# Node mixing on normalised rows kept in place, and kept turned rows in the second layer

**Trace summary.** One profiled execution on the slowest core, in us unless ns is written; L12 is line 12 of the kernel. 1 busy time (PEld: TensorE's weight loads), 2 busy tenths in 40 slices (PEclk: granted clock), 3 DMA queues, 4 the chain that ended last, 5 costly groups with the idle time before them and its releaser, 6 DMA issues. The chain is left out here.

```text
span 2456.8 us, 41814 instructions
## 1 busy us (share of the span) xinstructions
PE 2072.0 (84%) x12304; PEld 1725.5 (70%) x12305; DVE 1410.0 (57%) x2977; ACT 612.4 (25%) x2012; POOL 967.8 (39%) x842
## 2 busy tenths in 40 slices
PE   5497778997988888887149999995898949999997
PEld 3395557885666666665149999995455749999997
DVE  7964344442888888887853333332774464555553
ACT  0032113332222222222213333331343311111111
POOL 0231111222777777775423444442001134444443
PEclk9597778998999999999559999998998759999999
DMA  7910000002332323233261222222700422222221
GB/s 212 140 40 17 16 16 15 20 22 55 53 59 51 58 50 58 51 59 24 67 200 32 32 38 33 38 34 59 229 0 0 127 78 34 34 33 33 33 34 17
DMA packets 210383, 135.15 MB, mean 55 GB/s; under 512 B 140729, under 2 KB 189974, under 8 KB 210199
## 3 DMA queue, kind: packets, MB, share of 16 engines
q1 hardware_dynamic: 160192, 81.55, 13.2%
q0 software_dynamic: 40576, 52.03, 12.7%
q10 hardware_dynamic: 9558, 0.90, 0.3%
HBM read 91.19 MB, written 45.09 MB: 55 GB/s over the span
## 5 line engine op out<-in xcount | busy, mean ns | idle before, releaser
L1042 POOL DMA_INDIRECT D_hg<-table,D_pay x440 | 418.6, 951 | 138.7 <-issue 121.3
L1138 PE MATMUL bank<-D_val,D_hot 128*125 128x325 f32 x880 | 282.6, 444 | 6.1 <-DVE D_val L1082 3.0
L592 POOL DMA_INDIRECT slots<-A_sorted,A_dest_i x104 | 102.9, 989 | 445.2 <-DVE A_sorted L319 419.2
L1824 PEld LDWEIGHTS bank<-E_xT,E_w 128*128 128x128 f32 x2240 | 261.6, 194 | 2.8
L1824 PE MATMUL bank<-E_xT,E_w 128*128 128x128 f32 x2240 | 261.8, 277 | 0.0
L1092 DVE TENSOR_TENSOR G_agg<-G_agg,bank 125x325 f32 x440 | 215.3, 489 | 39.4 <-DVE G_agg L1092 23.3
L1645 POOL DMA_INDIRECT out_dram<-E_y,M_place x56 | 133.2, 2378 | 225.1 <-DVE E_y L1871 118.3
L1704 PEld LDWEIGHTS bank<-E_xT,E_w 128*128 128x128 f32 x1792 | 210.7, 193 | 2.8
L1704 PE MATMUL bank<-E_xT,E_w 128*128 128x128 f32 x1792 | 210.9, 276 | 0.0
L1645 POOL DMA_INDIRECT sums<-E_y,M_place x56 | 119.1, 2127 | 223.6 <-DVE E_y L1743 113.2
L1717 PE MATMUL bank<-M_w_out,E_hT 128*128 x896 | 202.8, 379 | 1.2 <-DVE E_y L1743 1.2
(11 more groups left out here) (397 smaller groups left out, 3465.3 us busy)
## 6 DMA issues: line engine op xcount, KB each, us to landing
W_w_in<-in_L_ffn_w_T SPq DMA_DIRECT2D x32, 341.0 KB
W_w_in<-in_L_ffn_W_T SPq DMA_DIRECT2D x16, 512.0 KB
M_w_out<-in_L_ffn_W_T SPq DMA_DIRECT2D x8, 1024.0 KB
slots<-A_work SPq DMA_DIRECT2D x8, 935.0 KB, 10.1
D_pay<-slots SPq DMA_DIRECT2D x110, 68.0 KB, 2.1
D_hg<-table,D_pay POOLq DMA_INDIRECT x440, 2.5
A_pay<-in_edge_attr SPq DMA_DIRECT2D x16, 400.0 KB, 5.7
xn_rows<-R_xn SPq DMA_DIRECT2D x10, 560.0 KB
```

The source lines that it names most:

```text
L1042: gp.indirect_dma_start(hg[:, b, j, :], None, g["table"], bass.IndirectOffsetOnAxis(ap=pay[:, b, j, AT + 1:PAY].bitcast(I32), axis=0)).the ...
L1138: pe.matmul(bank[4 + j][0:P, 0:VW], hot[:, b % VR, j, :], val[:, b % VR, j, :], start=True, stop=True).then_inc(s_main, 1)
L1824: pe.matmul(out, w13[:, b, c, part, m * 128:(m + 1) * 128], xT[:, b, c, :], start=c == 0, stop=c == 1)
```

**Old kernel.**

| | us |
|---|---|
| median of 3 runs (2452.82 to 2459.19) | 2458.22 |
| profiled execution, its own time | 2458.47 |
| its span | 2456.8 |
| TensorE busy with matmuls | 2072.0 (84%) |
| VectorE busy | 1410.0 (57%) |
| GpSimd busy | 967.8 (39%) |
| ScalarE busy | 612.4 (25%) |
| `attend`, start of the first and of the last addition of x1 | 223.7, 362.4 |
| `gat_finish`, VectorE, 5 divisions of 125x1280 (start 1164.7) | 14.6 |
| `gat_finish`, GpSimd, 5 additions of the bias (start 1166.3) | 19.3 |
| `gat_finish`, VectorE, one 125x1280 addition at 1179.2, and one at 1197.2 | 3.91, 1.47 |
| `l1_keys_values`, TensorE idle before its first transpose (at 1724.6) | 28.9 |

**Task.**

```python
def _L0_mix_ref(x, w_qkv, b_qkv, norm_g, norm_b, w_fc1, b_fc1, w_fc2, b_fc2):   # x is xn, 3125 x 256
    qkv = (x @ w_qkv + b_qkv)                  # 4 heads of 64; k is scaled
    attn = softmax(einsum('bhnd,bhne->bhde', k, v))      # 64 x 64 for each head, over all nodes
    xf = einsum('bhde,bhne->bhnd', attn, q)
    x = x + xf
    h = _layernorm(x, norm_g, norm_b)
    return x + gelu(h @ w_fc1 + b_fc1) @ w_fc2 + b_fc2

def _L1_mix_ref(x, w_qkv, w_out, b_out):
    k, v = instance_norm(k), instance_norm(v)  # over the 64 columns of a head, 8 heads
    dots = einsum('bhnd,bhne->bhde', k, v)
    out = einsum('bhnd,bhde->bhne', q, dots) / N
    return out @ w_out.T + b_out

def _L1_gnn_ref(x, edge_index, edge_attr, ...):
    node_feat = relu(x @ W_down.T + b_down)
    node_time_feat = segment_sum(relu(edge_attr @ W_time.T + b_time), src) / max(counts, 1)
    return x + relu(concat(node_feat, node_time_feat) @ W_fusion.T + b_fusion) @ W_up.T + b_up

xn = _layernorm(x)
x = x + _L0_gnn_ref(xn, ...) + _L0_mix_ref(xn, ...)      # graph attention: elu(heads + b)
x = x + _L0_ffn_ref(_layernorm(x), ...)
xn = _layernorm(x)
x = x + _L1_gnn_ref(xn, ...) + _L1_mix_ref(xn, ...)
x = x + _L1_ffn_ref(_layernorm(x), ...)
```

**Patch.** In `front`, the normalised rows of all 25 tiles are written once, by `body`, into the buffer that later holds x1, with a column of ones behind each tile. `attend` transposes from there, with no new normalisation; the identity matrix is accumulated into the folded matrix on TensorE, so that the product already holds the residual, and VectorE adds only the folded bias, which comes as 128 equal rows. The bias products of one row on TensorE are gone from `attend` and `mlp`; in `mlp` VectorE adds a broadcast bias to x instead. The statistics of x1 are taken one tile behind in `attend` and no longer after it. Four sort groups move from `mlp` into the fold. Several TensorE loops are written out.

In `gat_finish` the division and the bias become 100 instructions of 64 columns on VectorE, and the additions on GpSimd go (that of the time bias moves to GpSimd in `l1_keys_values`). In `l1_keys_values` the weights of the output are loaded after the first node tiles, the keys' weights are centred ahead of the values', and the transposed normalised rows of all tiles are kept. `l1_update` reads them: it neither normalises nor transposes x, the identity is in its matrix `c1`, and GpSimd adds the bias straight to x.

```diff
@@ -437,7 +439,7 @@
     attr = a["edge_attr_32"][0:EP * EM, :].rearrange("(p c) f -> p c f", c=EM)
     attr_rest = a["edge_attr_32"][EP * EM:E, :]
     slots_pf = g["slots"][0:SLOT * ET, :].rearrange("(p t) f -> p (t f)", p=SLOT)
-    BODY_AT, ATTEND_AT, MLP_AT = 12, 38, 64
+    BODY_AT, FOLD_AT, ATTEND_AT, MLP_AT = 12, 38, 42, 68
...
@@ -688,9 +690,10 @@
                           bank[7][:, 448:448 + 4 * NH].rearrange("p (k f) -> p k f", k=2)).then_inc(s_waT, 1)
             v.wait_ge(s_rstd, 1)
 
+            v.memset(x1[:, :, D:D + 1], 1.0)
+
             def normalise(t, b):
-                wait_count(v, s_tr, t - 1)
-                v.tensor_scalar(xn[:, b, 0:D], tile_of(g["x"], t), tile_of(g["mv"], t)[:, 0:1],
+                v.tensor_scalar(tile_of(x1, t)[:, 0:D], tile_of(g["x"], t), tile_of(g["mv"], t)[:, 0:1],
                                 g["rstd"][:, bass.ds(t, 1)], ALU.subtract, ALU.mult).then_inc(s_xn, 1)
 
...
             normalise(0, 0)
             over_tiles(v, body, T, 4)
             sort_step(BODY_AT + T + 2, 1)
+            sort_step(FOLD_AT + 2, 0)
+            v.tensor_copy(bqw[:, :, :], bq[:, :].unsqueeze(2).broadcast_to([128, KC, 128])).then_inc(s_c0b, 1)
...
                             ALU.subtract).then_inc(s_fold, 1)
+            sort_step(FOLD_AT + 3, 1)
             v.wait_ge(s_fold, 7)
...
-            def attend_in(t, b):
-                wait_count(v, s_b_tr, t - 1)
-                wait_count(v, s_b_x1, t - 1)
-                v.tensor_scalar(xn[:, b, 0:D], tile_of(g["x"], t), tile_of(g["mv"], t)[:, 0:1],
-                                g["rstd"][:, bass.ds(t, 1)], ALU.subtract, ALU.mult).then_inc(s_b_xn, 1)
+            sort_step(ATTEND_AT, 0)
+            sort_step(ATTEND_AT + 1, 1)
+            v.wait_ge(s_fold_pe, 6)
+            v.tensor_copy(c0b[:, :], bank[7][:, 0:D]).then_inc(s_c0b, 1)
+            v.wait_ge(s_c0b, 2)
+
+            def row_stats(t):
+                v.wait_ge(s_b_x1, t + 1)
+                v.bn_stats(tile_of(stats, t), tile_of(x1, t)[:, 0:D]).then_inc(s_b_st, 1)
 
             def attend(t, b):
-                if not at_last(t):
-                    attend_in(t + 1, 1 - b)
                 sort_step(t + ATTEND_AT + 2, b)
+                if inside(t - 1, T):
+                    row_stats(t - 1)
                 v.wait_ge(s_b_mm, t + 1)
-                v.wait_ge(s_b_xn, t + 1)
-                v.tensor_tensor(tile_of(x1, t), ps_h[b][0:P, 0:D], xn[:, b, 0:D], ALU.add).then_inc(s_b_x1, 1)
-            attend_in(0, 0)
+                v.tensor_tensor(tile_of(x1, t)[:, 0:D], ps_h[b][0:P, 0:D], c0b[0:P, :], ALU.add).then_inc(s_b_x1, 1)
             over_tiles(v, attend)
+            row_stats(T - 1)
             sort_step(ATTEND_AT + T + 2, 1)
-            v.wait_ge(s_b_x1, T)
-            layer_stats(v, x1, stats, mv1, rstd1, s_b_st, s_m_var)
+            v.wait_ge(s_b_st, T)
+            close_stats(v, stats, mv1, rstd1, s_b_st, T, s_m_var)
             v.wait_ge(s_m_rstd, 1)
 
 
             def mlp_in(t, b):
                 wait_count(v, s_m_tr, t - 1)
-                v.tensor_scalar(xn[:, b, 0:D], tile_of(x1, t), tile_of(mv1, t)[:, 0:1],
+                v.tensor_scalar(xn[:, b, :], tile_of(x1, t)[:, 0:D], tile_of(mv1, t)[:, 0:1],
                                 rstd1[:, bass.ds(t, 1)], ALU.subtract, ALU.mult).then_inc(s_m_xn, 1)
 
             def mlp_out(t, b):
-                v.tensor_tensor(tile_of(g["x"], t), tile_of(g["x"], t), tile_of(x1, t), ALU.add).then_inc(s_m_out, 1)
+                v.tensor_tensor(tile_of(g["x"], t), tile_of(g["x"], t), tile_of(x1, t)[:, 0:D], ALU.add).then_inc(s_m_sum, 1)
                 if inside(t + 2, T):
                     mlp_in(t + 2, b)
+                v.wait_ge(s_m_sum, t + 1)
+                v.tensor_tensor(tile_of(g["x"], t), tile_of(g["x"], t), fb2[:, :], ALU.add).then_inc(s_m_out, 1)
                 if inside(t, SORT_T - 1):
                     sort_step(t * 2 + MLP_AT + 2, 0)
...
@@ -792,9 +803,9 @@
                 pe.wait_ge(s_xn, t + 1)
                 wait_count(pe, s_xT, t)
                 for c in range(KC):
-                    pe.transpose(ps_t[b][:, c * 128:c * 128 + P], xn[:, b, c * 128:(c + 1) * 128], g["ident"][0:P, 0:P])
+                    pe.transpose(ps_t[b][:, c * 128:c * 128 + P], x1[:, t, c * 128:(c + 1) * 128], g["ident"][0:P, 0:P])
                 for c in range(KC):
-                    mm = pe.matmul(ps_g[c][:, 0:D + 1], xn[:, b, c * 128:(c + 1) * 128], xn[:, b, :], start=at_first(t), stop=at_last(t))
+                    mm = pe.matmul(ps_g[c][:, 0:D + 1], x1[:, t, c * 128:(c + 1) * 128], x1[:, t, :], start=at_first(t), stop=at_last(t))
...
+            for m in range(KC):
+                pe.matmul(bank[1 + m][:, m * 128:(m + 1) * 128], g["ident"][:, :], g["ident"][:, :], start=True, stop=False)
+            sort_group(pe, k, ps_sort, FOLD_AT + 1, 1)
+            sort_group(pe, k, ps_sort, FOLD_AT + 2, 0)
             pe.wait_ge(s_fold, 13)
             for c in range(KC):
...
+                for j in (m, 1 - m):
                     pe.matmul(bank[1 + m][:, j * 128:(j + 1) * 128], wqT[:, j, m * 128:(m + 1) * 128], attnT[:, j, :],
-                              start=True, stop=True)
+                              start=j != m, stop=True)
+            pe.wait_ge(s_c0b, 1)
             for j in range(KC):
-                mm = pe.matmul(bank[7][0:1, j * 128:(j + 1) * 128], bq[:, j:j + 1], attnT[:, j, :], start=True, stop=True)
+                mm = pe.matmul(bank[7][:, j * 128:(j + 1) * 128], bqw[:, j, :], attnT[:, j, :], start=True, stop=True)
             mm.then_inc(s_fold_pe, 1)
             pe.wait_ge(s_gram, 6)
 
             def turn(t, b):
-                pe.wait_ge(s_b_xn, t + 1)
+                if t > 1:
+                    pe.wait_ge(s_b_xT, t - 1)
                 for c in range(KC):
-                    mm = pe.transpose(ps_t[b][:, c * 128:c * 128 + P], xn[:, b, c * 128:(c + 1) * 128], g["ident"][0:P, 0:P])
+                    mm = pe.transpose(ps_t[b][:, c * 128:c * 128 + P], x1[:, t, c * 128:(c + 1) * 128], g["ident"][0:P, 0:P])
                 mm.then_inc(s_b_tr, 1)
 
...
@@ -852,11 +871,14 @@
                     turn(t + 1, 1 - b)
                 sort_group(pe, k, ps_sort, t + ATTEND_AT, b)
                 pe.wait_ge(s_b_xT, t + 1)
+                if t > 1:
+                    pe.wait_ge(s_b_x1, t - 1)
                 for c in range(KC):
-                    pe.matmul(ps_h[b][0:P, 0:D], xT[:, b, c, :], c0[:, c, :], start=c == 0, stop=False)
-                pe.matmul(ps_h[b][0:P, 0:D], g["ones"][0:1, 0:P], c0_row[:, :], start=False, stop=True).then_inc(s_b_mm, 1)
+                    mm = pe.matmul(ps_h[b][0:P, 0:D], xT[:, b, c, :], c0[:, c, :], start=c == 0, stop=c == 1)
+                mm.then_inc(s_b_mm, 1)
             turn(0, 0)
-            over_tiles(pe, attend)
+            for t in range(T):
+                attend(t, t % 2)
...
@@ -883,8 +905,8 @@
                 wait_count(pe, s_m_out, 2 * t - 2)
                 pe.wait_ge(s_m_g, t + 1)
                 for m in range(MC):
-                    pe.matmul(ps_h[b][0:P, 0:D], gT[:, b, m, :], fc2[:, m, :], start=m == 0, stop=False)
-                pe.matmul(ps_h[b][0:P, 0:D], g["ones"][0:1, 0:P], fb2[:, :], start=False, stop=True).then_inc(s_m_y, 1)
+                    mm = pe.matmul(ps_h[b][0:P, 0:D], gT[:, b, m, :], fc2[:, m, :], start=m == 0, stop=m == MC - 1)
+                mm.then_inc(s_m_y, 1)
...
@@ -1231,11 +1247,15 @@
             v.wait_ge(s_den, 1)
             v.reciprocal(den[:, :, :], den[:, :, :]).then_inc(s_den, 1)
             v.wait_ge(s_den, 2)
+            v.wait_ge(g["s_gat_bias"], 16)
 
             def divide(c):
-                t = slice(c * CH, (c + 1) * CH)
-                v.tensor_tensor(heads(t), heads(t), den[:, t, :].unsqueeze(3).broadcast_to([P, CH, NH, HD]),
-                                ALU.mult).then_inc(s_o, 1)
+                for t in range(c * CH, (c + 1) * CH):
+                    for h in range(NH):
+                        cols = slice(h * HD, (h + 1) * HD)
+                        o = v.scalar_tensor_tensor(out=agg[:, t, cols], in0=agg[:, t, cols], scalar=den[:, t, h:h + 1],
+                                                   in1=bias[:, :], op0=ALU.mult, op1=ALU.add)
+                o.then_inc(s_o, 1)
 
             def add(c):
                 t = slice(c * CH, (c + 1) * CH)
...
@@ -1262,29 +1282,18 @@
         @block.gpsimd
         def _(gp):
             gp.memset(one_less[:, :], -1.0).then_inc(s_const, 1)
-            gp.wait_ge(s_b, 16)
-            for c in range(T // CH):
-                t = slice(c * CH, (c + 1) * CH)
-                gp.wait_ge(s_o, c + 1)
-                gp.tensor_tensor(heads(t), heads(t), bias[:, :].unsqueeze(1).unsqueeze(1).broadcast_to([P, CH, NH, HD]),
-                                 ALU.add).then_inc(s_ob, 1)
...
@@ -1966,6 +1978,8 @@
```

(116 more changed lines are left out.)

40 lines of the change are left out of this document (13 added, 27 removed).

**Effect.** The edit saved 5.5% of the run time.

| | before | after |
|---|---|---|
| median of the runs, us | 2457.97 (2452.82 to 2459.19) | 2321.77 (2320.68 to 2325.5) |
| span of the profiled execution, us | 2456.8 | 2319.0 |

The ratio is 0.9452, with a 95% interval of 0.9435 to 0.947: the kernel is 136 us faster. The forecast was 106 us faster, and its range ended at 2325 us, 3 us above what was measured.

A forecast was written before the change was run, and what follows sets the result against it. It held `attend` bound not by work but by TensorE's wait for remade rows, at a low clock. Terms 65 + 9 + 17 + 5 + 4 + 4 + 8 = 112 us, taken as 106, gave 2352 us, range 2325 to 2385.

The forecast's parts named there:

- In `attend` nothing is bound by work; kept rows take the wait away.: `attend`: TensorE waits 32.3 us for rows made again on VectorE; kept rows remove that wait and the 21.6 us bias product.
- 3.2 us a tile, `attend` falls from 145 to 80.: `attend`: about 2.6 us a tile each for TensorE and VectorE, 3.2 us with semaphore delays, so -65 us.
- The clock.: `attend`: TensorE's granted clock stands near 0.69 against 1.00 in `mlp`; the work left was priced at full clock.
- The statistics leave the border, -9.: Between `attend` and `mlp`: the statistics of x1, 8.3 of 10.3 us, leave the border, -9 us.
- `mlp` loses its bias product, 17.3 us, and the additions fit.: `mlp`: TensorE loses a 17.3 us bias product; 25 VectorE additions of 0.42 us fit, VectorE being busy 14.6 of 30 us.
- Four sort groups move into the fold, -5.: Fold: four sort groups move into its waits, -5 us.
- `gat_finish`, -4.: `gat_finish`: 14.6 us of divisions become 100 short instructions, about 20 us, but GpSimd no longer works beside VectorE, -4 us.
- The keys and values start 4 us earlier.: `l1_keys_values`: the stage starts some 4 us earlier.
- `l1_update`, -8.: `l1_update`: bound by TensorE, it loses 9.5 us of transposes; 18.1 us of GpSimd additions were not the limit, -8 us.
- held back for new waits: Whole kernel: a few us of the 112 us sum are lost to new waits, leaving 106 us.

**Why the prediction was wrong in size and right in its main mechanism.**

**The main cause.** The kernel went from 2458 to 2322 us mainly because the pass that applies the folded matrix to the 25 node tiles (`attend`) fell from 138.7 to 58.5 us between its first and last result. Keeping the normalised rows of all tiles in place, with the TensorE loops that read them written out and nothing else of the change, made the kernel 71.7 us faster (2385.73 us). Before, the rows of a tile were made again in one of two buffers, which came free only when the result of two tiles before had been added, so TensorE waited about 1.4 us in each tile; and in the same pass it ran at a granted clock of 0.73 (0.70 in its middle), that is for much of the time at 1.2 and not 2.4 GHz.

**The 80 us of `attend`, step by step.** A tile here is the mean distance of the pass's 25 results, so there are 24 distances. "Round trip" means that TensorE may start the transposes of a tile only when the result of two tiles before has been added; the "one-row product" is TensorE's bias product, which contracts a single row. The runs give a path from 5.78 to 2.44 us a tile. The order is one of several, and in another the shares would differ.

| step | us a tile | gain over 24 distances, us |
|---|---|---|
| before | 5.78 | |
| the kernel before with its bias product widened to 128 rows (127 of zeros), clock 1.00 | 4.38 | 33.6 |
| the kernel after, with the round trip and the one-row product put back (there VectorE, among other things, no longer normalises in the pass) | 3.96 | 10.1 |
| the same without the round trip | 3.02 | 22.6 |
| the same without the one-row product (the kernel after) | 2.44 | 13.9 |

**"In `attend` nothing is bound by work; kept rows take the wait away."** Right, and shown both ways: kept rows alone gained 72 us, and one wait put back into the kernel after cost 35.8 us (2357.6 us) at an unchanged clock.

**"3.2 us a tile, `attend` falls from 145 to 80."** This is the step that failed. I took 2.6 us of work for TensorE and as much for VectorE, and added 0.6 us for semaphores. It took 2.44 us: 24 x 0.76 = 18 us less, more than the 3 us by which the forecast missed its range. Two things were mis-sized. The work: instructions on both engines start closer together than they last, so a sum of durations overstates a packed pass. In one tile without waits VectorE's five instructions last 2.54 us and TensorE's 14 last 2.73 us (0.38, 1.32 and 1.03), but the same instructions of the next tile start 2.25 and 2.24 us later; a statistic of 0.42 us was followed by the next start after 0.33 to 0.35 us. The allowance: 0.2 us and not 0.6 us a tile are left over that. TensorE sits idle for 0.7 us before its transposes in the whole pass, and for 3.6 us in three waits for ScalarE's copy of a sort product; the other delays lie beside the work of an engine. The pass fell by 80.2 us against the forecast 65, half of the 30 us by which the whole forecast missed.

**The clock.** The forecast priced the pass after at full clock and so contained this gain without a term for it; it named the wait beside the low clock and nothing else, and that was too simple. A wait of 1.56 us a tile with no one-row product in the pass kept a clock of 1.00. With the waits of before left in, a bias product over 128 rows instead of one row, equal in count and columns, raised the clock from 0.70 to 1.00 and made the kernel 35.5 us faster (2421.85 us); filling the wait with three products did the same (2422.4 us). With a shorter wait (0.93 us), in the kernel after, the one-row product did no harm to the clock. So in this pass the low clock was seen only where both met, a wait of about 1.4 us and next to it the one-row product; how long the wait has to be was not tried. The Trainium skill, "TensorE: Matmul & The Clock Gate", section "What's actually happening", says that the gate sets the clock by how busy TensorE has lately been. The filled wait agrees (0.70 to 1.00 with more work). The pair of bias products does not sort by the busy time of the profile: the kernel before was busy for 30.3 of 40 us at 0.70, the one with the wide product for 26.1 of 40 us at 1.00. Part of the 30.3 us is the low clock itself, which makes the same products last longer; but at the upper clock the one-row pair lasts no less than the wide pair (0.69 and 0.59 us), so its busy time does not explain the lower clock.

**"The statistics leave the border, -9."** From the last result of `attend` to the first of `mlp` it was -10.0 us, since VectorE takes them between two tiles in `attend`.

**"`mlp` loses its bias product, 17.3 us, and the additions fit."** `mlp` took 20.8 us less. With the one-row bias products alone put back it took 18.5 us more than after, so the term holds. VectorE's additions cost nothing visible: TensorE stayed busy for 30.0 of 30 us.

**"Four sort groups move into the fold, -5."** The first result of `attend` came 7.1 us earlier although the fold carries four groups more, but that this is near the forecast may be luck. 4.6 to 5.3 us of the 7.1 also appeared with the old fold, with kept rows alone and with the wide bias product, and the groups took only 2.3 us out of `mlp` (196.2 us before, 193.9 us with the bias products put back). What goes with the early starts is the clock in the fold: from 195 to 205 us it stood at 0.69 in the kernel before, and at 0.99 and 0.96 in those two; after, it is 1.00 up to the first result. No run changed the fold alone.

**"`gat_finish`, -4."** -5.2 us. The 100 short instructions on VectorE took 19.67 us against an estimate of 20, and the first four additions of 1,280 columns took 1.5 us instead of 3.9 to 4.5, as GpSimd no longer adds beside them. The Trainium skill, "SBUF — State Buffer", section "SBUF: two separate sides", says that VectorE, in an instruction with two SBUF inputs as here, and a GpSimd instruction that reads SBUF share a port pair, which one of them holds for its whole instruction. The traces agree: 3.91 us beside GpSimd, 1.47 us without.

**"The keys and values start 4 us earlier."** The first transpose of `l1_keys_values` came 6.3 us earlier (TensorE's idle time before it fell from 28.9 to 23.7 us), and the stage then lost 5.6 us. The second half of the centring of the weights now stands between the first and second tile, so the first key products came 6.1 us behind the first transpose instead of 3.3. And the bias of the time features, moved to GpSimd there, stalled a normalisation of VectorE for as long as it ran (0.41 us otherwise):

```profile
1638.91 3.31 POOL L2008 TENSOR_TENSOR time<-time,K_extra 125x1600 f32<-125x1600 f32 x1
```

```profile
1639.02 3.35 DVE L2036 TENSOR_SCALAR K_xn<-x_nodes,mv,rstd 125x256 f32 x1
```

That cost was not in the forecast. By the traces the two delays are 2.8 and 2.9 us, about the 5.6 us together; no run separates them.

**"`l1_update`, -8."** -8.0 us between its first and last result, and 1.9 us ahead of it.

**The rest.** 6 us of the sum had been held back for new waits, which came to about that only in the keys and values. `edge_aggregation`, whose code is the same, took 3.6 us less (573.4 and 569.8 us); no run explains that, and in the traces of the six experiments, also with the same code, it took 569.7 to 575.3 us.

**What to carry to other kernels.**

Look for a circle before adding up work: when an engine waits for a buffer that comes free only at the end of its own chain, breaking the circle gives the wait, and here it gave the clock with it. The tile then came close to what its busiest engine needs by the distance of starts, 2.44 against 2.24 us; an allowance of 0.6 us for semaphores was too much. Where the granted clock of a pass is low, price the pass at both levels, and, after what this case showed, look for products of very few rows next to its waits: fold them into another product, widen them with zero rows, or add the bias on an engine that has time. When work moves to GpSimd, check what VectorE does at that moment.

**What the runs showed of the hardware.**

- A product that contracts one row took no less time at full clock than one that contracts 128 (0.69 and 0.59 us for two instructions of 256 columns). In the same kernel, beside waits of 1.4 and 1.56 us a tile, the granted clock was 0.70 with the first and 1.00 with the second.
- Added work made the kernel faster: three unused products of 256 columns in a wait took it from 2458.28 to 2422.4 us.
- 100 VectorE instructions of 64 columns with a mean length of 0.28 us took 19.67 us together, so that one started every 0.197 us.
- A VectorE normalisation of 256 columns took 3.35 us instead of 0.41 beside one GpSimd addition of 3.31 us.
